# Cross-attention on eight cores: context stored in contiguous pieces, key chunks of 512 and another order of the first stages

## The diff under test

The host stores the context in two new arrays. By columns it is cut in six pieces (0 to 256, 512, 768, 1024, 1536 and 1661 tokens), and in each piece what belongs to one partition lies together. By rows it is padded with zeros and stored so that a partition's slots lie together, which includes the last slot; the two small transfers and the fill with zeros for that slot go. Key chunks are 512 tokens and not 416 (the last is 125), the chunks of maxima 512 and not 400 (the last is 61). `norms` comes ahead of the second keys, the queries ahead of the second chunk, and the first maxima ahead of the third chunk. Two unread fp32 products between the halves of the first chunk go.

```diff
@@ -34,12 +34,15 @@
 SOFT = DH ** -0.5
 Q_SCALE = 32.0 * SOFT
 S_SCALE = 2.0 ** -10
+TEXT = 1597
+CONTEXT = 256
+PIECES = ((0, 256), (256, 512), (512, 768), (768, 1024), (1024, 1536), (1536, 1661))
 P_SHIFT = 14 * LN2
 
 
-def xattn(nc, ctx, ctxT, first_in, keys_in, query_in, values_in, image_in, output_in, bout, out):
+def xattn(nc, rows_laid, columns_laid, first_in, keys_in, query_in, values_in, image_in, output_in, bout, out):
     S, C = out.shape
-    T, E = ctx.shape[0] - IP, ctx.shape[1]
+    T, E = TEXT, CONTEXT
     NE = E // P
     MG = 2
     CG = C // MG
@@ -55,9 +58,9 @@
     T_TAIL = (NT - 1) * P
     TK = T + 64
     assert TAIL <= 64 and T_TAIL + STACK == TK
-    KC = 416
+    KC = 512
     K_CUT = [slice(c, min(c + KC, TK)) for c in range(0, TK, KC)]
-    MC = 400
+    MC = 512
     M_CUT = [slice(c, min(c + MC, T)) for c in range(0, T, MC)]
     NCH = len(K_CUT)
     WIDE = 512
@@ -99,7 +102,7 @@
             assert at == width
             return [tile] + views
 
-        cT_raw = sb("cT_raw", [P, NE, TK], F32)
+        cT_raw = sb("cT_raw", [P, NE * TK], F32)
         c_rows = sb("c_rows", [P, NT, E], F32)
         first_sb, wk_first, ip_cols, col_sb = bundle("first_sb", first_in, (NE, QUAD * DH), (NE, IP), (1, 6))
         keys_sb, wk_rest = bundle("keys_sb", keys_in, (NE, C - QUAD * DH))
@@ -167,7 +170,15 @@
 
         first_landed, keys_landed, query_landed, values_landed, image_landed, output_landed, bout_landed = (sem(n) for n in (
             "first_landed", "keys_landed", "query_landed", "values_landed", "image_landed", "output_landed", "bout_landed"))
-        C_CUT = [slice(c, c + KC // 2) for c in range(0, 2 * KC, KC // 2)] + K_CUT[2:]
+        C_CUT = [slice(*piece) for piece in PIECES]
+        assert C_CUT[-1].stop == TK and tuple(rows_laid.shape) == (P, NT * E) and columns_laid.shape[0] == E * TK
+
+        def context(e, tokens):
+
+            piece = next(cut for cut in C_CUT if cut.start <= tokens.start and tokens.stop <= cut.stop)
+            at = NE * piece.start + e * (piece.stop - piece.start) - piece.start
+            return cT_raw[:, at + tokens.start:at + tokens.stop]
+
         cT_in = [sem(f"cT_in{i}") for i in range(len(C_CUT))]
         rows_in = [sem(f"rows_in{h}") for h in range(3)]
@@ -205,11 +216,11 @@
         def stages_of(text):
             return [tuple(int(w) if w.isdigit() else w for w in stage.split()) for stage in text.split(",")]
 
-        PE_ORDER = stages_of("""k0 0, k1 0, norms, k0 1, q 0, q 1, k0 2, m 0 0, m 0 1, k0 3, k1 1, m 0 2, m 0 3, v 0, turn 0, s 0, s 1, k1 2,
-            v 1, k1 3, v 2, s 2, v 3, s 3, v 4""")
-        ACT_ORDER = stages_of("""k0 0, k1 0, k0 1, q 0, q 1, k0 2, k0 3, rows 0, rows 1, k1 1, v 0, s 0, k1 2, s 1, v 1, k1 3, rows 2, v 2, s 2,
+        PE_ORDER = stages_of("""k0 0, norms, k1 0, q 1, q 0, k0 1, m 0 0, k0 2, k0 3, m 0 1, k1 1, m 0 2, m 0 3, v 0, turn 0, s 0, s 1,
+            k1 2, v 1, k1 3, v 2, s 2, v 3, s 3, v 4""")
+        ACT_ORDER = stages_of("""k0 0, k1 0, q 1, q 0, k0 1, k0 2, k0 3, rows 0, rows 1, k1 1, v 0, s 0, k1 2, s 1, v 1, k1 3, rows 2, v 2, s 2,
             v 3, s 3, v 4, read 0""")
-        DVE_ORDER = stages_of("""k0 0, k1 0, norms, weights, k0 1, q 0, q 1, k0 2, m 0 0, m 0 1, k0 3, m 0 2, m 0 3, parts 0, k1 1, turned 0, v 0,
+        DVE_ORDER = stages_of("""norms, k0 0, weights, k1 0, q 1, q 0, m 0 0, k0 1, k0 2, k0 3, m 0 1, m 0 2, m 0 3, parts 0, k1 1, turned 0, v 0,
             rows 1, k1 2, lo 0 0, v 1, k1 3, v 2, rows 2, lo 0 2, v 3, v 4, lo 0 3, m 1 0, m 1 1, m 1 2, m 1 3, parts 1, turned 1""")
         POOL_ORDER = stages_of("""const 1, const 2, power, unit, identity, scale 0, rows 0, const 3, const 4, lo 1, first 0, first 1,
             values 1""")
@@ -392,16 +403,13 @@
         @block.sync
         def _(sp):
             def columns_load(i):
-                cut = slice(C_CUT[i].start, min(C_CUT[i].stop, T))
-                sp.dma_start(cT_raw[:, :, cut], ctxT.rearrange("(e p) t -> p e t", p=P)[:, :, cut]).then_inc(cT_in[i], 16)
-                if i == len(C_CUT) - 1:
-                    sp.dma_start(cT_raw[:, :, T:TK], ctxT.rearrange("(e p) t -> p e t", p=P)[:, :, T - 64:T]
-                                 ).then_inc(cT_in[i], 16)
+                cut = C_CUT[i]
+                sp.dma_start(cT_raw[:, NE * cut.start:NE * cut.stop],
+                             columns_laid[E * cut.start:E * cut.stop].rearrange("(p c) -> p c", p=P)).then_inc(cT_in[i], 16)
 
             def rows_load(h):
                 s = ROW_SLOTS[h]
-                full = slice(s.start, min(s.stop, NT - 1))
-                sp.dma_start(c_rows[:, full, :], ctx[full.start * P:full.stop * P, :].rearrange("(s p) c -> p s c", p=P)
+                sp.dma_start(c_rows[:, s, :].rearrange("p s c -> p (s c)"), rows_laid[:, s.start * E:s.stop * E]
                              ).then_inc(rows_in[h], 16)
 
             for i in range(len(C_CUT)):
@@ -409,10 +417,6 @@
             sp.dma_start(values_sb[:], values_in).then_inc(values_landed, 16)
             for h in range(3):
                 rows_load(h)
-
-            sp.wait_ge(pool_init, 1)
-            for at in (0, 64):
-                sp.dma_start(c_rows[at:at + TAIL, NT - 1, :], ctx[T_TAIL:T, :]).then_inc(rows_in[2], 16)
 
             def stack_rows(stack, quad, r, part):
@@ -438,9 +442,7 @@
 
         @block.gpsimd
         def _(pool):
-            nc.gpsimd.memset(c_rows[:, NT - 1, :], 0.0).then_inc(pool_init, 1)
-
-            nc.gpsimd.memset(half_pow[:], -0.5)
+            nc.gpsimd.memset(half_pow[:], -0.5).then_inc(pool_init, 1)
             nc.gpsimd.memset(q_stack[:, 1:QUADS, :], 0.0).then_inc(q_zero, 1)
             nc.gpsimd.memset(max_cols[:], 0.0)
             nc.gpsimd.memset(aug[:, 0, :, ONE0:ONE0 + 1], X_SCALE)
@@ -560,7 +562,7 @@
                                             scale=K_SCALE)
 
             def rows(h):
-                act.wait_ge(rows_in[h], 16 if h < 2 else 48)
+                act.wait_ge(rows_in[h], 16)
                 for n, slots in row_pieces(h):
                     last = nc.scalar.activation(aug[0:n, 0, slots, X0:X0 + E], c_rows[0:n, slots, :], ACT.Copy,
                                                 scale=X_SCALE)
@@ -887,12 +889,10 @@
                 for i, cut in enumerate(C_CUT):
                     if cut.start < start or cut.stop > K_CUT[c].stop:
                         continue
-                    if weights is wk_stack and i == 1:
-                        unread(2)
-                    pe.wait_ge(cT_in[i], 16 if i < len(C_CUT) - 1 else 32)
+                    pe.wait_ge(cT_in[i], 16)
                     for e in range(NE):
                         last = nc.tensor.matmul(dst[:, cut.start - start:cut.stop - start], weights[:, e, :],
-                                                cT_raw[:, e, cut], start=(e == 0), stop=(e == NE - 1))
+                                                context(e, cut), start=(e == 0), stop=(e == NE - 1))
                 return last
 
             def k0(c):
@@ -911,7 +911,7 @@
                 slots, rows, dst = v_slots(i)
                 for s in range(slots.start, slots.stop):
                     for e in range(NE):
-                        last = nc.tensor.matmul(dst[:, s - slots.start, :], cT_raw[:, e, s * P:s * P + rows],
+                        last = nc.tensor.matmul(dst[:, s - slots.start, :], context(e, slice(s * P, s * P + rows)),
                                                 wv_ip[:, e, :], start=(e == 0), stop=(e == NE - 1))
                 return last
@@ -1160,6 +1160,22 @@
         return np.concatenate(np.split(np.asarray(w), w.shape[0] // rows), axis=1)
 
 
+    assert ctx.shape[1] == TEXT + IP and E == CONTEXT
+    slots = -(-TEXT // P)
+
+    def context_rows(c):
+
+        laid = np.zeros((slots * P, E), np.float32)
+        laid[:TEXT] = c[:TEXT]
+        start = (slots - 1) * P
+        laid[start + 64:start + 64 + tail] = c[start:TEXT]
+        return laid.reshape(slots, P, E).transpose(1, 0, 2).reshape(P, slots * E)
+
+    def context_columns(c):
+
+        columns = np.concatenate([c[:TEXT].T, c[TEXT - 64:TEXT].T], axis=1).reshape(E // P, P, TEXT + 64)
+        return np.concatenate([columns[:, :, a:b].transpose(1, 0, 2).reshape(-1) for a, b in PIECES])
+
     Wq = np.asarray(L0_xattn_W_q)
     half_c = C // 2
     own_head = (channel_head[:, None] == np.repeat(np.roll(np.arange(HEADS), 1), IP)[None, :]).astype(np.float32)
@@ -1172,8 +1188,8 @@
         b, half = divmod(core, halves)
         rows = slice(half * P, (half + 1) * P)
         arrays = {
-            "ctx": ctx[b],
-            "ctxT": ctx[b].T,
+            "rows": context_rows(ctx[b]),
+            "columns": context_columns(ctx[b]),
             "first": np.concatenate([by_rows(Wk[:, :QUAD * DH], P), by_rows(ctx[b, -IP:].T, P), columns], axis=1),
             "keys": keys_in,
             "query": np.concatenate([by_rows(Wq, half_c), by_rows(x[b, rows].T, half_c)], axis=1),
```

## What the kernel has to compute

```python
q, k, v = heads(x @ W_q), heads(text @ W_k), heads(text @ W_v)
probs_t = softmax(q @ k.T * 8 ** -0.5)              # 1597 text tokens
text_out = probs_t @ v
qsem = l2norm(probs_t @ text)                       # 256 wide for each head
fused = q @ k_ip.T * 8 ** -0.5 + 0.5 * qsem @ l2norm(ip).T
ip_out = (softmax(fused) * spatial_mask) @ v_ip
out = (text_out + ip_out) @ W_out + b_out + x
```

## Baseline

| | before |
|---|---|
| median of 3 runs | 147.43 us (147.23 to 147.47) |
| the profiled execution | 147.86 us, span 146.1 us |
| TensorE products busy | 138.3 us (95%) |
| VectorE busy | 94.4 us (65%) |
| ScalarE busy | 88.7 us (61%) |
| GpSimd busy | 52.9 us (36%) |
| DMA packets | 5693 for 6.22 MB; under 512 B 1427, under 2 KB 5086 |
| granted clock of TensorE by core | 0.993 to 1.000 |

### Profiler output for the unedited kernel

One profiled execution on the slowest core, in us unless ns is written; L12 is line 12 of the kernel. 1 busy time (PEld: TensorE's weight loads), 2 busy tenths in 40 slices (PEclk: granted clock), 3 DMA queues, 4 the chain that ended last, 5 costly groups with the idle time before them and its releaser, 6 DMA issues.

```text
span 146.1 us, 3213 instructions; the slowest of 8 cores (144.6 to 146.1 us)
## 1 busy us (share of the span) xinstructions
PE 138.3 (95%) x1291; PEld 107.9 (74%) x1291; DVE 94.4 (65%) x177; ACT 88.7 (61%) x178; POOL 52.9 (36%) x61
## 2 busy tenths in 40 slices
PE   7889979999999899999999999999999999999982
PEld 7686657775777577787787787877877888888761
DVE  0025796599786888976785876867777745062652
ACT  3033659980396696876767868849849763740240
POOL 5714793542005061161341530720711610618110
PEclk9999999999999999999999999999999999999999
DMA  4899611066600000000000000000000000000000
GB/s 86 159 269 311 232 35 27 5 168 171 170 0 2 4 0 0 4 2 0 4 0 0 4 0 0 0 4 0 0 4 0 2 4 0 0 4 0 0 2 22
DMA packets 5693, 6.22 MB, mean 43 GB/s; under 512 B 1427, under 2 KB 5086, under 8 KB 5678
## 3 DMA queue, kind: packets, MB, share of 16 engines
q1 hardware_dynamic: 5150, 5.57, 14.2%
q10 hardware_dynamic: 528, 0.44, 1.4%
HBM read 4.55 MB, written 0.08 MB: 32 GB/s over the span
## 4 chain that ended last, share of the span: by engine, by line
PE 77%; DVE 11%; DMA 5%; ACT 3%; issue 2%; SPq 0%; DVEq 0%
PE val_ps L1037 22%; PE val_ps L1038 19%; PE val_ps L1040 18%; DMA cT_raw<-in_ctxT 5%; DVE mx L735 5%; PE sc_ps L1005 4%; PE val_ps L894 3%; PE max_ps L971 3%; DVE p_lo L313 2%; PE sc_ps L894 2%; PE max_ps L914 1%; ACT aug L565 1%; DVE aug L660 1%; DVE k_stack L676 1%; PE val_ps L980 1%
## 5 line engine op out<-in xcount | busy, mean ns | idle before, releaser
L1037 PE MATMUL val_ps<-aug,p_hi 128*128 128x269 f16 (+1 forms) x260 | 71.8, 279 | 0.6 <-DVE p_lo L313 0.5
L1038 PE MATMUL val_ps<-aug,p_hi 128*128 128x269 f16 (+1 forms) x260 | 71.4, 278 | 0.0
L1040 PE MATMUL val_ps<-aug,p_lo 128*128 128x269 f16 x240 | 66.7, 278 | 0.0
L585 ACT ACTIVATE p<-sc_ps 128x1024 f32<-128x1024 f32 (+1 forms) x40 | 34.8, 870 | 15.3 <-PE sc_ps L1005 15.3
L735 DVE TENSOR_REDUCE mx<-max_ps 128x2 f32<-128x1024 f32 (+2 forms) x30 | 33.9, 1131 | 13.6 <-PE max_ps L971 8.7
L587 ACT ACTIVATE p_hi<-sc_ps 128x1024 f16<-128x1024 f32 (+1 forms) x40 | 34.8, 870 | 0.0
L319 POOL COPY aug<-v_parts 128x208 f16<-128x208 f16 (+2 forms) x21 | 11.5, 549 | 60.7 <-PE val_ps L1038 60.7
L1037 PEld LDWEIGHTS val_ps<-aug,p_hi 128*128 128x128 f16 (+1 forms) x260 | 25.3, 97 | 7.9 <-issue 1.0
L1038 PEld LDWEIGHTS val_ps<-aug,p_hi 128*128 128x128 f16 (+1 forms) x260 | 25.5, 98 | 3.8
L1040 PEld LDWEIGHTS val_ps<-aug,p_lo 128*128 128x128 f16 x240 | 23.4, 98 | 4.2
L313 DVE TENSOR_TENSOR p_lo<-p,p_hi 128x1024 f16<-128x1024 f32 x20 | 24.5, 1225 | 2.4 <-ACT p_hi L587 2.1
(11 more groups left out here) (135 smaller groups left out, 138.2 us busy)
## 6 DMA issues: line engine op xcount, KB each, us to landing
c_rows<-in_ctx SPq DMA_DIRECT2D x3, 512.0 KB, 9.8
cT_raw<-in_ctxT SPq DMA_DIRECT2D x4, 208.0 KB, 7.0
k_stack<-k_hi SPq DMA_DIRECT2D x8, 103.8 KB, 2.4
cT_raw<-in_ctxT SPq DMA_DIRECT2D x1, 416.0 KB, 8.5
k_stack<-k_lo SPq DMA_DIRECT2D x4, 103.8 KB, 2.4
image_sb<-in_image SPq DMA_DIRECT2D x1, 400.5 KB, 3.9
cT_raw<-in_ctxT SPq DMA_DIRECT2D x1, 349.0 KB, 8.5
values_sb<-in_values SPq DMA_DIRECT2D x1, 228.0 KB, 9.0
```

The source lines that it names most:

```text
L585: nc.scalar.activation(p_32[0:n, :, s0:s0 + k, :].rearrange("p a s q -> p a (s q)"), src, ACT.Exp, bias=P_SHIFT, scale=S_SCALE)
L1037: nc.tensor.matmul(acc, hi, x_hi, start=(s == 0), stop=False)
L1038: last = nc.tensor.matmul(acc, hi, x_lo, start=False, stop=(s == NT - 1))
L1040: nc.tensor.matmul(acc, p_lo[:, par, a, s, :], x_hi, start=False, stop=False)
```

## On the chip

Run time went up by 1.0%.

The changed kernel takes 149.11 us (median of 14 runs, 148.57 to 149.57) against 147.28 us for the kernel before beside it (14 runs). The medians differ by 1.83 us. The ratio is 1.0104, with a 95% interval from 1.0081 to 1.0127: slower by about 1.5 us (1.2 to 1.9), where 1.9 us of gain were forecast and 145.5 us named.

The account below looks back on a forecast made before the run. It took TensorE as the limit in the first third, except where it waits for data. Gains of 1.85 - 0.3 + 0.4, about 1.9 us, gave 145.5 us, with a range from 144.3 to 146.7 us.

Parts of the forecast that it names:

- The value products are untouched: Long run of value products on TensorE after the first third: the change leaves them as they were, only starting earlier.
- The first two pieces land between 5 and 6 us, at near 303 GB/s: Start of the kernel: contiguous context pieces, 2 KB and more at a time, arrive near 303 GB/s, not 216.
- The idle 1.24 us and the 0.61 us of unread products go, less 0.3 us for waits for weights: Between the first key chunk's halves on TensorE: 1.85 us go, about 0.3 us return as second keys and queries await weights.
- Behind the first chunk all engines simply move ahead: After the early gains: TensorE, ScalarE and VectorE are closely filled and shift earlier, with no gain or loss of their own.
- 0.4 us of the stand still between 20 and 25 us comes back: TensorE's 0.80 us idle behind VectorE's maxima: chunks of 512 start the first maxima earlier and nearly empty the last, gaining 0.4 us.
- The way to the other side: Before the value products: weights queue behind larger pieces, about 0.7 us more waiting, longer VectorE chunks; 148.3 us, slower chance 0.07.

## Review

### Why the prediction was wrong

The main cause of the slower time: the change cut the maxima of the head pairs 1, 2 and 3 (VectorE reads the largest score of each query out of PSUM), which run between the value products, into chunks of 512 tokens and not 400. VectorE reads such a chunk in 1.23 us and not 0.99 us. Pairs 2 and 3 have one pair of PSUM banks for all their chunks, so TensorE's next score product waits until VectorE has read the last. Pair 1 alternates between two pairs of banks and waits less. The first two pairs of value products lasted 14.09 and 11.57 us and not 13.79 and 10.50: 1.37 us lost. These chunks alone, put into the kernel before, brought it from 147.83 to 149.20 us (ratio 1.0087, 1.0048 to 1.0126) with the same two lengths. With them taken out of it, the changed kernel took 148.02 us, level with the kernel before (ratio 1.0012, 0.9979 to 1.0046).

That level result shows the second miss, which is the larger one: without this loss the change would still not have gained. Forecast and result lie 3.4 us apart (1.9 us of gain, 1.5 us of loss); 1.4 us of it are these chunks, and the other 2 us are gain that didn't come ahead of the value products.

Step by step:

- *The value products are untouched.* This step failed, and it decided the sign. The constant that cuts pair 0's maxima ahead of the value products also cuts those of pairs 1 to 3. VectorE was busy 11.59 of 13.79 us in the first of these pairs, and the places of pair 2's four chunks left 1.60 and 1.48 us between the first three. That holds 0.34 + 0.99 us with their latencies but not 0.39 + 1.23. The total time of the maxima didn't change (33.9 us in both pages), so the sums of busy time couldn't show it. The short last chunk saves nothing in return, since it must wait for the long one ahead of it.
- *The first two pieces land between 5 and 6 us, at near 303 GB/s.* Failed on the cores that set the time. The half chunk that needs the second piece starts at 7.27 us on the slowest core, against 7.88 us before: 0.6 us gained, not about 2. The rate between 5 and 10 us rose from 216 to 238 GB/s there, and in the mean of the cores from 209 to 256. On four of the eight cores the piece did land by about 6 us. The Trainium skill, page "DMA: Bandwidth & Descriptors", section Specifications, puts the least transfer for full rate at 512 bytes. By that the 832-byte rows of before were past it already and longer rows would gain nothing; here the rate rose by a fifth, so these runs don't bear that out for rows above 512 bytes.
- *The idle 1.24 us and the 0.61 us of unread products go, less 0.3 us for waits for weights.* Failed. On the slowest core an idle 1.07 us stayed, because the unread products had filled time in which the piece was still on its way: taking them out lengthens the wait and gains nothing on a core whose piece is late (they were not put back into the changed kernel by themselves). The cores whose piece was early gained, but they don't set the time. The 0.3 us that were to be lost to weights has no wait behind it: on the slowest core TensorE waits for no weights between 7.27 and 13 us. A loss of 0.3 us did come, from other work (next step), so that term is right by luck.
- *Behind the first chunk all engines simply move ahead.* Half right: they did, but on a longer chain. From the second half of the first key chunk to the first value product took 23.95 us before (core 0) and 24.25 us after. Of this, 13.16 and 13.57 us lie ahead of the first turn of maxima, since two chunks of second keys now take 1.97 us each and not 1.57 and stand ahead of it. The new order gives back 0.37 us: with the old one it was 24.62 us. The later chunk of second keys is shorter, but the first value product then waits 0.52 us for GpSimd's columns. Over all cores the first value product came 0.34 us earlier in the mean.
- *0.4 us of the stand still between 20 and 25 us comes back.* It didn't: 0.86 us against 0.80 us. The last two maxima got shorter (1.41 us and not 1.87), but the second to last began 0.26 us later, and the turn of the maxima behind them is a chain from VectorE to TensorE and back, 1.4 us before and 1.5 us after.
- *The way to the other side: later keys, and chunks of 1024 elements that hold VectorE, 148.3 us.* Its second half was the right mechanism, but I placed it where VectorE feeds the first scores and not between the value products, and gave it too little weight beside a chance of 0.07.

The sum as measured is 1.37 us lost between the value products less 0.34 us gained ahead of them, 1.03 us for the mean core. The measured 1.0104 is 1.5 us, with an interval from 1.2 to 1.9 us, so some 0.5 us stay without a cause. The spread of the cores doesn't give it clearly: in the mean of the runs the slowest core lies 0.98 us above the mean of the eight in the changed kernel and 1.03 us in the kernel before (in its runs beside the experiments); by medians it is 1.05 and 0.78 us. Why the pieces reach the cores at such different times wasn't tested.

### What to carry to other kernels

A chunk size belongs to every stage that uses it: look up all of them, and for each ask who frees the buffer. Where two engines take turns on one buffer, the period is the product plus the read, so three long chunks and a short one can be worse than four equal ones, here by 1.37 us, though the busy time is the same. A product that nobody reads and that is shorter than the wait it stands in costs nothing on that core, and may hold the clock: look at what the core that sets the time does there before it is taken out. And a gain read from one core's wait holds only if the transfer behind it really lands earlier on the slowest core.

### What the runs showed of the hardware

- VectorE's maxima from PSUM took 0.28 us for 128 x 122 elements, 0.99 us for 128 x 800 and 1.23 us for 128 x 1024.
- The clock of TensorE fell behind waits of about 2 us. With the context cut out of long rows and no unread products, TensorE stood idle 2.52, 2.13 and 1.95 us on three cores, and the granted clock was 0.50 to 0.56 between 9 and 12 us there (1.2 GHz for nearly all of it). From the second half of the first key chunk to the first value product such a core took 25.92 us, and one that kept its clock 24.23 us. Idle times of 1.60 us and less left the clock at 1.00. With four unread passes (0.61 us) put ahead of a remaining wait of 1.68 us it stayed at 1.00 on all cores, and the ratio to the kernel before was 1.0137 and not 1.0233. The Trainium skill, page "TensorE: Matmul & The Clock Gate", section "HAM oscillation — how this bites in real kernels", describes a clock that falls to half in waits for transfers; that it fell to half behind waits for a transfer, 0.50 on the core that had waited 2.52 us, agrees.
- Longer rows raised the transfer rate. Between 5 and 10 us the eight cores moved 256 GB/s each in the mean where a piece lay together in 2 KB per partition, 217 where the same pieces of 256 columns were cut out in rows of 1 KB, and 209 in the kernel before with rows of 832 bytes; between 10 and 15 us it was 314, 282 and 288 GB/s. With the layout undone and the pieces of 256 columns kept, the second half chunk started at 8.64, 8.06 and 8.03 us on the three latest cores; with the layout, the latest core started it at 7.27 us.
